# Front of a fused attention and expert kernel: input in two transfers, first projection in parts, fp32 idle products, new orders, averaging matrix written by GpSimd

## The edit

1. The first pair's input comes in two transfers of 256 KB, one on each of two queues, instead of four of 128 KB; the statistics wait for a whole transfer each.
2. `avg` is no longer loaded from HBM: GpSimd writes it with a memset and two `affine_select`, ahead of its own DMA issues.
3. The weights lie in HBM chunk by chunk, so that each of the ten chunk transfers reads one contiguous piece.
4. The high part of the first two weight chunks is made by VectorE (phase P1h, behind G2b) instead of ScalarE.
5. G3x is split into its two images (G3x0, G3x1), and the next pair's statistics can stand between them.
6. The first projection (G3a of pair 0) is issued in parts: all products with `s_h` that are ready come first, those with `s_l` later.
7. `WARM`: 2 + 2 + 5 idle fp32 products of `avg` with itself, ahead of G2a, G2b and G3a, each group behind a wait for `avg`.
8. New `ORDER` lists for TensorE, ScalarE and VectorE over the whole kernel, and a new `FILL` (70 idle bf16 products instead of 67, in other places).

The diff, cut:

```diff
     "tensor": """
-        G2a.0 G2b.0 T1.0 G3a.0 G2a.1 T2.0 G2b.1 G3b.0 G3c.0 G3d.0 G3a.1 G3b.1 T3.0 G3c.1 G3d.1 T6.0 G4q.0 G4k.0 M0.0 M1.0 Mr0.0
...
+        G2a.0 G2b.0 G3a.0 G3b.0 G2a.1 G2b.1 T1.0 G3c.0 G3d.0 T2.0 G3a.1 G3b.1 G3c.1 G3d.1 T3.0 G4k.0 T6.0 G4q.0 M0.0 M1.0 Mr0.0
...
     "vector": """
-        G1.0 G2a.0 G2b.0 P1.0 G3x.0 P2.0 G1.1 T1.0 G2a.1 G3a.0 G2b.1 G3x.1 T2.0 G3b.0 G3c.0 G3d.0 G3n.0 T3.0 G3m.0 G3a.1 G3b.1 T5.0
...
+        G1.0 G2a.0 G2b.0 P1h.0 P1.0 G3x0.0 P2.0 G1.1 G2a.1 G3x1.0 G2b.1 G3a.0 T1.0 G3x0.1 G3x1.1 G3b.0 G3c.0 G3d.0 G3n.0 T2.0 G3m.0
...
-FILL = {("G4q", 1): 2, ("M0", 0): 3, ("Mr0", 0): 10, ("Ws0", 0): 5, ("Ws1", 0): 4, ("Wv1", 0): 5, ("Wt2", 0): 1, ("Wt1", 1): 2, ("Ws3", 1): 1, ("L1t0", 1): 12, ("L1t1", 1): 3, ("LM1b", 0): 1, ("LM1r", 0): 5, ("LM2a", 0): 1, ("LM2b", 0): 2, ("LM1a", 1): 6, ("V10", 0): 1, ("V20", 1): 1, ("E1c", 0): 2}
+FILL = {("M0", 0): 7, ("M1", 0): 2, ("Mr0", 0): 7, ("G4q", 1): 5, ("Ws1", 0): 2, ("M0", 1): 5, ("M1", 1): 2, ("Ws1", 1): 1, ("Wt2", 1): 3, ("Wt1", 1): 1, ("WOt0", 1): 1, ("L2q", 0): 1, ("L2k", 0): 1, ("LM1a", 0): 6, ("LM2a", 0): 2, ("LM2a", 1): 5, ("LM1r", 0): 5, ("LM1b", 1): 6, ("S12", 0): 1, ("LT2", 0): 2, ("LT1", 1): 1, ("S23", 1): 2, ("LT2", 1): 2}
+
+WARM = {("G2a", 0): 2, ("G2b", 0): 2, ("G3a", 0): 5}
...
         @block.sync
-            for img in range(2):
-                sp.dma_start(gn_c[0][:, 1, 256 * img:256 * img + 256], x_chan[0, 1, :, 256 * img:256 * img + 256]).then_inc(x_first[2 + img], 16)
+            sp.dma_start(gn_c[0][:, 1], x_chan[0, 1]).then_inc(x_first[1], 16)
...
-                sp.dma_start(raw[k][:, a:b], w_all[k, :, a:b]).then_inc(w_loaded[n], 16)
+                at_n = P * sum(hi - lo for _, (lo, hi) in W_CHUNKS[:n])
+                sp.dma_start(raw[k][:, a:b], w_all[at_n:at_n + P * (b - a)].rearrange("(p c) -> p c", p=P)).then_inc(w_loaded[n], 16)
...
         @block.gpsimd
+            by_group = avg[:].rearrange("p (g e) -> p g e", e=GROUP)
+            pool.memset(avg[:], 1.0 / GROUP).then_inc(avg_made, 1)
+            pool.wait_ge(avg_made, 1)
+            pool.affine_select(out=by_group, in_=by_group, pattern=[[-GROUP, P // GROUP], [0, GROUP]], compare_op=ALU.is_ge, fill=0.0, base=0, channel_multiplier=1).then_inc(avg_made, 1)
+            pool.wait_ge(avg_made, 2)
+            pool.affine_select(out=by_group, in_=by_group, pattern=[[GROUP, P // GROUP], [0, GROUP]], compare_op=ALU.is_ge, fill=0.0, base=GROUP - 1, channel_multiplier=-1).then_inc(avg_loaded, 16)
...
         @block.scalar
-            for img in range(2):
-                act.dma_start(gn_c[0][:, 0, 256 * img:256 * img + 256], x_chan[0, 0, :, 256 * img:256 * img + 256]).then_inc(x_first[img], 16)
-            act.dma_start(avg[:], c_avg).then_inc(avg_loaded, 16)
+            act.dma_start(gn_c[0][:, 0], x_chan[0, 0]).then_inc(x_first[0], 16)
...
         @block.vector
+                if phase == "P1h":
+
+                    for n in range(2):
+                        k, (a, b) = W_CHUNKS[n]
+                        v.wait_ge(w_loaded[n], 16)
+                        v.tensor_copy(w_h[:, k, a:b], raw[k][:, a:b]).then_inc(w_high[n], 1)
...
         @block.tensor
+                if (phase, i) in WARM:
+                    pe.wait_ge(avg_loaded, 16)
+                for _ in range(WARM.get((phase, i), 0)):
+                    pe.matmul(b[:, 0:P], avg[:], avg[:], start=True, stop=True)
...
+            def first_projection(phase, i):
+
+                qk, v = bank(phase, i)[:, 0:512], bank(phase, i)[:, 512:768]
+                (x_high, x_low), (qk_high, qk_low), (v_high, v_low) = tokens(i, 0, P), weights(W_CQK, W_CV), weights(W_CV, W_CO)
+                for k in range(CT):
+                    wait(pe, S["gn_norm"], at("gn_norm", "G2b", i, k + 1))
+                    pe.wait_ge(w_high[k], 1)
+                    pe.matmul(qk, x_high(k), qk_high(k), start=k == 0, stop=False, skip_group_check=True)
+                for k in range(CT):
+                    pe.wait_ge(w_low[k], 1)
+                    pe.matmul(qk, x_high(k), qk_low(k), start=False, stop=False, skip_group_check=True)
+                for k in range(CT):
+                    pe.wait_ge(w_high[2 + k], 1)
+                    pe.matmul(v, x_high(k), v_high(k), start=k == 0, stop=False, skip_group_check=True)
+                wait(pe, S["xparts"], at("xparts", "G3x0", i, 1))
+                for k in range(CT):
+                    pe.matmul(qk, x_low(k), qk_high(k), start=False, stop=k == CT - 1, skip_group_check=True)
+                for k in range(CT):
+                    pe.matmul(v, x_low(k), v_high(k), start=False, stop=False, skip_group_check=True)
+                for k in range(CT):
+                    pe.wait_ge(w_low[2 + k], 1)
+                    o = pe.matmul(v, x_high(k), v_low(k), start=False, stop=k == CT - 1, skip_group_check=True)
+                o.then_inc(full_of(phase, i), 1)
```

More of the change, by code:

```diff
@@ L73 @@
     "tensor": """
-        G2a.0 G2b.0 T1.0 G3a.0 G2a.1 T2.0 G2b.1 G3b.0 G3c.0 G3d.0 G3a.1 G3b.1 T3.0 G3c.1 G3d.1 T6.0 G4q.0 G4k.0 M0.0 M1.0 Mr0.0
-        G4q.1 Ws1.0 M2.0 G4k.1 Ws0.0 M0.1 M3.0 M1.1 Wv1.0 M2.1 Mr0.1 Mr1.0 B.0 M3.1 Wv0.0 Ws2.0 Ws3.0 Ws0.1 Wt0.0 Mr1.1 Wt1.0 Wv3.0
-        Ws3.1 WOt0.0 Wv2.0 Ws2.1 Wt2.0 Wt3.0 Ws1.1 WOt1.0 WOp0.0 WOp1.0 Wv0.1 Wv1.1 Wv3.1 Wv2.1 Wt1.1 Wt0.1 Wt2.1 Wt3.1 WOt0.1
-        L1t0.0 L1t1.0 WOt1.1 WOp0.1 WOp1.1 L2q.0 L1t0.1 L1t1.1 L2k.0 LM1a.0 LM1b.0 L2q.1 LM1c.0 L2k.1 LM2a.0 LM2b.0 LM1a.1 LM2c.0
@@ L78 @@
[L78 to L81, removed]
@@ L82 @@
-        E2s.1 X7.1
+        G2a.0 G2b.0 G3a.0 G3b.0 G2a.1 G2b.1 T1.0 G3c.0 G3d.0 T2.0 G3a.1 G3b.1 G3c.1 G3d.1 T3.0 G4k.0 T6.0 G4q.0 M0.0 M1.0 Mr0.0
+        G4q.1 Ws1.0 M2.0 G4k.1 M0.1 M3.0 M1.1 Ws0.0 Mr0.1 Wv1.0 Mr1.0 M2.1 Wv0.0 Ws2.0 Ws3.0 B.0 M3.1 Ws0.1 Mr1.1 Wv2.0 Wv3.0 Ws3.1
+        Wt0.0 Wt1.0 Wt2.0 Wt3.0 Ws2.1 WOt0.0 Ws1.1 WOt1.0 WOp0.0 WOp1.0 Wv3.1 Wv2.1 Wv1.1 Wv0.1 Wt3.1 Wt2.1 Wt1.1 Wt0.1 L1t0.0
+        WOt1.1 L1t1.0 WOt0.1 WOp1.1 WOp0.1 L2q.0 L2k.0 L1t0.1 L1t1.1 LM1a.0 LM1b.0 L2q.1 LM1c.0 L2k.1 LM2a.0 LM2b.0 L2v.0 LM1a.1
@@ new lines @@
+        LM1r.0 LM2c.0 LM2a.1 LM1b.1 LM1c.1 L2v.1 S10.0 S11.0 S12.0 LM2b.1 LM2r.0 V10.0 S13.0 V11.0 V12.0 LM1r.1 S20.0 V13.0 S21.0
+        S22.0 V20.0 S23.0 LT1.0 V21.0 LM2c.1 V22.0 V23.0 S10.1 S11.1 LT2.0 S12.1 LM2r.1 LOt1.0 LOt2.0 V10.1 V11.1 S13.1 LOp1.0
+        LOp2.0 S20.1 V12.1 V13.1 S21.1 S22.1 LT1.1 V20.1 S23.1 V21.1 V22.1 E1a1.0 V23.1 E1a0.0 LOt1.1 LT2.1 E1b.0 LOt2.1 LOp1.1
+        E1c.0 LOp2.1 X0.0 X1.0 X2.0 X3.0 E2t.0 E1a0.1 X4.0 E1a1.1 X5.0 E1b.1 X6.0 E1c.1 X0.1 X1.1 X7.0 X2.1 E2s.0 X3.1 E2t.1 X4.1
@@ L83 @@
+        X5.1 X6.1 E2s.1 X7.1
     """,
     "scalar": """
[L85 to L88, removed]
@@ L89 @@
-        LM2r.1 Q2b.0 LOt1.0 S11.1 LOt2.0 Q1a.1 S12.1 S13.1 S20.1 E1n.0 Q1b.1 S21.1 S22.1 E1y.0 S23.1 LOt1.1 Q2a.1 E1a0.0 Q2b.1
-        E1a1.0 E1b.0 E1c.0 LOt2.1 E1n.1 E1y.1 E1a1.1 E1a0.1 E2t.0 E1b.1 E1c.1 E2t.1
+        G2b.0 P2.0 G3a.0 G3b.0 G2b.1 G3c.0 G3d.0 T2.0 G3a.1 G3n.0 G3b.1 T2x.0 G3c.1 G3d.1 G4k.0 G4q.0 G3n.1 G4o.0 Mr0.0 P4.0 G4q.1
+        Ws1.0 G4k.1 P3.0 Ws0.0 Wv1.0 Mr1.0 Mr0.1 Wv0.0 Ws2.0 Ws3.0 P6.0 G4o.1 Ws0.1 Mr1.1 Wv2.0 Wv3.0 Ws3.1 Ws2.1 WOt0.0 WOt1.0
+        Ws1.1 Wv3.1 Wv2.1 Wv1.1 L1n.0 Wv0.1 L1y.0 WOt1.1 L1t1.0 WOt0.1 L1t0.0 L1n.1 L2q.0 L1y.1 L1t0.1 L1t1.1 L2k.0 L2q.1 L2k.1
@@ L91 @@
+        L2o.1 P5.0 L2v.0 L2o.0 LM1r.0 L2v.1 S10.0 S11.0 S12.0 LM2r.0 S13.0 LM1r.1 Q1a.0 S20.0 Q1b.0 S21.0 S22.0 S23.0 Q2a.0 Q2b.0
+        S10.1 S11.1 S12.1 LOt1.0 LOt2.0 LM2r.1 Q1a.1 S13.1 S20.1 Q1b.1 E1n.0 S21.1 S22.1 E1y.0 S23.1 Q2a.1 E1a1.0 Q2b.1 E1a0.0
+        LOt1.1 E1b.0 LOt2.1 E1c.0 E1n.1 E1y.1 E2t.0 E1a0.1 E1a1.1 E1b.1 E1c.1 E2t.1
     """,
     "vector": """
-        G1.0 G2a.0 G2b.0 P1.0 G3x.0 P2.0 G1.1 T1.0 G2a.1 G3a.0 G2b.1 G3x.1 T2.0 G3b.0 G3c.0 G3d.0 G3n.0 T3.0 G3m.0 G3a.1 G3b.1 T5.0
@@ L94 @@
[L94 to L97, removed]
@@ L98 @@
-        E1n.1 X1.0 X2.0 X3.0 E1a1.1 E1a0.1 X4.0 E2l.0 X5.0 X6.0 E1c.1 X0.1 X1.1 X2.1 X3.1 X4.1 E2y.0 X5.1 E2l.1 X7.0 X6.1 E2y.1 X7.1
+        G1.0 G2a.0 G2b.0 P1h.0 P1.0 G3x0.0 P2.0 G1.1 G2a.1 G3x1.0 G2b.1 G3a.0 T1.0 G3x0.1 G3x1.1 G3b.0 G3c.0 G3d.0 G3n.0 T2.0 G3m.0
+        G3a.1 T3.0 G3b.1 G3c.1 G3d.1 T5.0 G4b.0 G3n.1 M0.0 M1.0 G3m.1 G4b.1 M2.0 Ws1.0 M0.1 M3.0 M1.1 Ws0.0 M2.1 Ws2.0 Ws3.0 B.0
+        M3.1 R.0 R.1 Ws0.1 Wt0.0 Wt2.0 Wt3.0 Wt1.0 Ws3.1 WOt0.0 Ws2.1 WOt1.0 Ws1.1 WOp0.0 WOp1.0 L1n.0 Wt3.1 Wt2.1 Wt0.1 Wt1.1
@@ L99 @@
+        WOt1.1 L1t1.0 WOt0.1 L1t0.0 WOp1.1 WOp0.1 L1n.1 L2b.0 L1t1.1 L1t0.1 LM1a.0 LM1b.0 LM1c.0 L2b.1 LM2a.0 LM2b.0 LM1a.1 LM2c.0
+        LM2a.1 LM1b.1 LM1c.1 LM2b.1 LT1y.0 LM2c.1 LT2y.0 LOt1.0 LOt2.0 LOp2.0 LOp1.0 E1n.0 LT1y.1 E1a1.0 E1a0.0 LT2y.1 LOt1.1 LOt2.1
+        LOp1.1 E1c.0 LOp2.1 E1n.1 X0.0 X1.0 X2.0 X3.0 E2l.0 E1a0.1 E1a1.1 X4.0 X5.0 X6.0 E1c.1 X0.1 X1.1 X7.0 X2.1 E2y.0 X3.1 X4.1
+        E2l.1 X5.1 X6.1 E2y.1 X7.1
     """,
@@ L172 @@
     "gn_mean": dict(G1=4), "gn_dev": dict(G2a=1), "gn_seed": dict(G2b=1), "gn_scale": dict(G2b=1),
```

(38 more changed lines are left out.)

## The program it belongs to

```python
x = x + conv(gn(x), ...)      # GroupNorm, then shifted-window attention
t = tokens(x)
t = t + attn(ln(t), ...)      # LayerNorm, then causal attention over the whole image
t = t + ffn(ln(t), ...)       # LayerNorm, 8 experts, the best two gates weighted

def gn(v, G=32, eps=1e-05):   # mean and variance over one image and 8 channels
    g = v.reshape(B, H, W, G, C // G)
    m = jnp.mean(g, axis=(1, 2, 4), keepdims=True)
    s = jnp.var(g, axis=(1, 2, 4), keepdims=True)
    return ((g - m) / jnp.sqrt(s + eps)).reshape(v.shape)

def conv(x, Wq, Wk, Wv, ...): # windows of 8x8 tokens, shifted by 4; q and k normalised
    q, k, v = xw @ Wq.T, xw @ Wk.T, xw @ Wv.T + bv
```

## The kernel as it stood

| | before |
|---|---|
| median of 3 runs | 259.73 us (259.29 to 260.39) |
| profiled execution, its own time | 259.43 us |
| span of the slowest core in it | 257.6 us |
| spans of the 8 cores | 252.2 to 257.6 us |
| mean granted TensorE clock of the cores | 0.920 to 0.953 |
| TensorE busy (share of the span) | 219.7 us (85%) |
| VectorE busy | 157.8 us (61%) |
| ScalarE busy | 115.3 us (45%) |
| GpSimd busy | 21.5 us (8%) |
| idle products in bf16 | 67, 20.9 us busy |

### Its profile

How to read it: one execution, slowest core, us unless ns; L and a number is a source line. 1 busy time by engine, 2 the same in 40 slices (tenths; PEclk the granted TensorE clock), 3 DMA queues, 4 the chain that set the end, 5 groups by cost and what they waited for, 6 DMA issues and landing times. The chain is left out here.

```text
span 257.6 us, 8391 instructions; the slowest of 8 cores (252.2 to 257.6 us)
## 1 busy us (share of the span) xinstructions
PE 219.7 (85%) x3643; PEld 164.1 (64%) x3643; DVE 157.8 (61%) x338; ACT 115.3 (45%) x204; POOL 21.5 (8%) x29
## 2 busy tenths in 40 slices
PE   0379996979768797998988888889998999999994
PEld 0268893555565695965636654567667787788883
DVE  2397679467445464753989831404323688988886
ACT  1438848886143425628333296574785203300000
POOL 6000000213100000000533300000000000000000
PEclk9999998895757868899999988999999999999999
DMA  5989700000000000000000000000000000000022
GB/s 137 272 173 371 221 0 3 3 3 5 3 5 3 5 3 5 0 4 0 3 3 0 3 3 3 3 4 3 3 5 0 3 0 1 0 3 0 0 84 82
DMA packets 6899, 9.11 MB, mean 35 GB/s; under 512 B 1556, under 2 KB 5584, under 8 KB 6608
## 3 DMA queue, kind: packets, MB, share of 16 engines
q1 hardware_dynamic: 6272, 8.23, 11.2%
q10 hardware_dynamic: 432, 0.33, 0.5%
q0 software_dynamic: 160, 0.02, 0.1%
HBM read 7.53 MB, written 1.05 MB: 33 GB/s over the span
## 5 line engine op out<-in xcount | busy, mean ns | idle before, releaser
L918 PE MATMUL ps<-w_h,s_h 128*128 128x512 f32 (+1 forms) x144 | 52.1, 362 | 3.7 <-DVE s_l L751 2.2
L918 PE MATMUL ps<-w_h,s_l 128*128 128x512 f32 (+1 forms) x144 | 50.6, 351 | 0.0
L918 PE MATMUL ps<-w_l,s_h 128*128 128x512 f32 (+1 forms) x144 | 50.4, 350 | 0.0
L842 DVE TENSOR_REDUCE lm<-ps 128x4 bf16<-128x1024 f32 (+1 forms) x24 | 27.7, 1218 | 13.6 <-PE ps L1150 13.6
L918 PEld LDWEIGHTS ps<-w_h,s_h 128*128 128x128 f32 x144 | 28.3, 196 | 9.2 <-DVE s_l L751 2.9
L664 DVE SCALAR_TENSOR_TENSOR res<-ps,gates,res 128x256 f32<-128x256 f32 x64 | 30.7, 483 | 4.1 <-PE ps L918 1.1
L918 PEld LDWEIGHTS ps<-w_l,s_h 128*128 128x128 f32 x144 | 28.3, 197 | 3.3
L918 PEld LDWEIGHTS ps<-w_h,s_l 128*128 128x128 f32 x144 | 28.2, 196 | 3.3
L421 POOL TENSOR_TENSOR w_l<-w_raw,w_h 128x512 fp32r<-128x512 f32 (+1 forms) x14 | 16.6, 1193 | 122.1 <-PE ps L1150 64.7
L580 ACT ACTIVATE probs<-ps 128x768 f32<-128x768 f32 x32 | 23.6, 816 | 5.7 <-PE ps L1185 5.6
L937 PE MATMUL ps<-identb 128*128 128x512 bf16 x67 | 20.9, 436 | 1.1 <-DVE cm L794 0.6
(11 more groups left out here) (182 smaller groups left out, 368.6 us busy)
## 6 DMA issues: line engine op xcount, KB each, us to landing
w_raw<-in_w_all SPq DMA_DIRECT2D x2, 1024.0 KB, 13.1
w_raw<-in_w_all SPq DMA_DIRECT2D x2, 512.0 KB, 9.9
res<-in_x_nat SPq DMA_DIRECT2D x2, 512.0 KB, 11.7
out<-res SPq DMA_DIRECT2D x8, 128.0 KB, 1.8
w_raw<-in_w_all SPq DMA_DIRECT2D x2, 256.0 KB, 6.9
w_raw<-in_w_all SPq DMA_DIRECT2D x4, 128.0 KB, 6.6
fo<-in_x_chan SPq DMA_DIRECT2D x1, 512.0 KB, 8.0
fo<-in_x_chan ACTq DMA_DIRECT2D x2, 128.0 KB, 4.1
```

Source lines behind the costliest of these rows:

```text
L842: v.tensor_reduce(dst, src, AX.X, ALU.max).then_inc(free_of(phase, i, s), 1)
L918: o = pe.matmul(dst, lhs[a](k), rhs[b](k), start=n == 0, stop=n == len(terms) - 1)
```

## On the chip

New time over old: 0.9847, so faster.

The changed kernel takes 256.69 us (median of 10 runs, 254.42 to 259.04) against 260.33 us for the kernel before beside it. The ratio is 0.9847 with a 95% interval of 0.9814 to 0.9880: 1.5% faster. The mean of the eight cores' spans, taken over the runs that enter the ratio (those of before: the ones beside the first experiments), falls from 256.0 to 251.9 us.

The account below looks back on a forecast made before the run. The front was taken as a chain of waits, with throttled stretches behind it. Of a 4.7 us lead (3.5 from the first projection, 1.2 from the gap), 3.5 were kept: 259.7 - 3.5 = 256.2 us, range 252.8 to 259.6.

Parts of the forecast that it names:

- the front's lead: Up to the third projection part: first projection 3.5 us earlier plus a gap of 1.2 gone, 4.7 us; 3.5 us kept.
- let the input decide: First averaging product: with GpSimd writing the matrix, input sets its start; statistics end at 7.2 us, about 1.4 us gained.
- The first projection in parts: First projection: six products run before x's low part; it ends near 15.2 us, 3.5 earlier, and the second follows without gap.
- The third part of the projection: Behind the second projection: waits for the second image's low part, behind the next pair's statistics; 3.5 of 4.7 us kept.
- run at half pace: First projection: twelve products take 4.2 us, the second's 2.15; after idle products the other six take 1.1 us.
- The new orders: Behind the front: they change who waits in two throttled stretches; no gain expected beyond the lead.
- The way to the other side: Two stretches behind the front: granted clock a tenth lower costs 4.5 us, new waits 1, giving 261.7 us; slower 0.11.

Follow-up runs that it names:

- the first experiments: The follow-up runs made first, beginning with the new front and the later orders of before, against the kernel before: ratio 0.9836; the text does not say where they end.

## Afterwards

### Why the forecast sum came out though two of its steps failed

The kernel became 1.5% faster (ratio 0.9847, 256.69 us) where 256.2 us were forecast. **The main cause is the new front, up to the first bias reduction: with it alone, and the later orders of the kernel before, the ratio was 0.9836 (0.9790 to 0.9881), and with the idle fp32 products left out as well it was 0.9845 (0.9801 to 0.9888). The new later orders bring nothing as a sum: alone they made the kernel slower, 1.0085 (1.0049 to 1.0120), and behind the new front they cost 0.3 us of mean span.** That the sum came out so closely is partly luck: the front's lead was to be 3.5 us and was 2.1, and the rest appeared far behind it, in a stage where the forecast expected nothing. Step by step:

- The forecast let the input decide once the matrix is no longer loaded, and put 1.4 us on it. The first half was right: the matrix was ready at 2.1 us and the averaging product now follows the statistics. The size was wrong for the slow cores. With two transfers of 256 KB the input lands at 4.3 us on four cores and at 6.5 to 8.6 us on the other four, so on the profiled core the statistics ended at 8.39 us, not at 7.2, and 0.14 us were gained; the mean of the cores gained 1.8. The cores with late input also reached the end of the projections at 35.1 to 37.1 us, where the others were there by 32.9 us. With the input put back in four transfers, the first averaging product started at 5.5 to 7.5 us on all cores and the ratio was 0.9803 (0.9746 to 0.9859), not distinguishable from the change.
- The first projection in parts was to end 3.5 us earlier and to let the second follow without its gap, 4.7 us in all. Right in mechanism and close in size: on the profiled core it ended 2.5 us earlier, the second began 3.9 us earlier. With the first projection in one piece the mean end of all eight projections went from 33.8 back to 36.0 us (35.9 in the kernel before), and the ratio was 0.9883 (0.9841 to 0.9926).
- The third part of the projection was to wait for the second image's low part, and 3.5 us were to be kept. The wait was named and its size missed: the lead was 1.6 us at the third projection and nothing at the end of the eighth on the profiled core, 2.1 us in the mean of the cores. This is the term of the sum that was too large.
- The first projection was said to run at half pace, and the idle products to give it the full one. This step failed as a reason for the time. They do give the pace: the second projection's products are 0.23 us apart from 16.07 us on, and those of the first projection of the kernel before were 0.43 us apart. But six of the eight cores then show a new stretch at half clock. The windows of core 5 from 18 to 26 us, first of the change, then of the kernel with waits in place of the idle products (columns: stretch, length, busy PE PEld DVE ACT POOL, granted clock, DMA share, GB/s):

```profile
18.00:26.00 8.00, 6.80 (x30) 5.62 (x29) 7.15 (x22) 5.16 (x12) 0.00 (x0) 0.79 0.98 309
18.00:26.00 8.00, 6.79 (x38) 5.66 (x37) 5.57 (x21) 6.14 (x15) 0.00 (x0) 1.00 0.98 301
```

  With the idle products TensorE is at 2.4 GHz early, waits for the next pair's statistics, is granted 1.2 GHz for a part of these 8 us and issues 30 products; without them it is granted 2.4 GHz throughout and issues 38. The mean end of the projections is 33.8 us in both. With the same number of instructions and no work at all the kernel was as fast, 0.9828 (0.9780 to 0.9876), and with products of 4 columns 0.9811 (0.9775 to 0.9847). Take the 36 instructions away too, and the ratio is 0.9976 (0.9938 to 1.0015).

  The trace shows where that is lost: TensorE stops for 0.5 to 2 us, released by nothing in the profile, at fixed counts of its instruction stream that lie multiples of 256 apart (give or take one), and with 36 instructions fewer ahead each stop falls 18 products later in the work. The window stage took 53.4 us in place of 51.4, and such stops in it 12.1 us in place of 10.8. So they make up 1.3 of the 2.0 us that this stage lost; why the stops became longer is not shown. The Trainium skill, "Runtime: NRT & Kernel Launch", section "Instruction fetch mechanics", says that an engine's instructions come in blocks of 256 by DMA and that the cost of a block boundary is mostly hidden. This case's traces agree on the blocks (the stops' spacing; and a queue for instructions that moved 30 packets and 0.49 MB, 16 KB each) and not on the cost: in the stage of small products the stops are not hidden.
- The new orders were to bring no gain beyond the lead. Right as a sum, wrong as a picture. The lead shrank to 1.1 us at the end of the window stage and grew to 4.3 us at the end of the causal stage; with the old later orders it was 3.5 and 4.9 us at the same places. The new ones lengthen the window stage and shorten the causal one. With the idle products missing they cost 2.2 us of mean span.
- The way to the other side was that a denser front lowers the granted clock behind it. For the front it did not happen: with the front alone the granted clock of the stretches from 40 to 65 and from 65 to 95 us was 0.91 and 0.74 (means of the cores), 0.83 and 0.70 before. In the changed kernel the second stretch did fall, to 0.65, and with the later orders alone to 0.60, so that part comes from the orders. It was made up behind: over the whole span the mean granted clock was 0.940 with the change and 0.937 before.

What stays open: the front's own lead is about 2 us of the 4.1 us of mean span that were gained. The rest appears between the window stage and the end of the causal stage, which took 91.3 us instead of 94.4. Seven of the eight cores of the kernel before have a stretch of 3.4 us at half clock there, between 131 and 156 us, and none of the changed kernel; but with the front alone and with the later orders alone it is gone too (one core and none), so what removes it was not found, and its worth was not measured apart. Only the stops of the instruction stream were moved on purpose, in one place. The matrix by GpSimd with the idle products, put into the kernel before, gained 1.0% (0.9897, 0.9851 to 0.9943) with a lead of only 0.3 us at the end of the projections; how much of that is the stream's shift and how much the clock was not separated. The weights in contiguous chunks and the two weight copies moved to VectorE were never taken out alone, so their share in the front is not known.

### What to carry to other kernels

In a kernel with thousands of small products, a change of a few instructions early in TensorE's stream can move the time far behind it: 36 of them were worth 1.5% here with one set of later orders and 0.1% with another. Before a gain is put down to the work of added instructions, run the same number of instructions without work. Count the stops that nothing in the profile releases, stage by stage, and compare them between kernels. On eight cores, look at a wait on every core: when a transfer lands at 4.3 us on one and at 8.6 us on another, the late one decides, and here the late cores were still behind at the end of the kernel.

### What the runs showed of the hardware

- TensorE stood still for 0.5 to 2.3 us between products of 64 columns, released by nothing in the profile, at fixed counts of its instructions: the stops of over 1 us lay multiples of 256 instructions apart (give or take one), at the same counts on at least seven of eight cores, and with 36 instructions removed ahead of them they fell 18 products with their weight loads later. Idle time that nothing in the profile releases was 9.1 us between 45 and 105 us in the kernel before and 10.8 us in the changed one (means of the cores); from 105 to 200 us, where products have 128 to 512 columns, it was 2.0 and 1.6 us, and behind 200 us nothing.
- An fp32 product of 4 columns with a weight load of 128 was hardly cheaper than one of 128 columns: ten passes took 2.27 us against 2.48 us, both before the clock's first rise.
- At a kernel's start products can run at half pace although the window shows a granted clock of 1.00: in the kernel before, where TensorE had done nothing until 8.68 us, products of 512 columns stood 0.43 us apart at 16.4 us and 0.23 us apart from 20.3 us on. 512 columns in 0.43 us are 1.2 GHz. The Trainium skill, "TensorE: Matmul & The Clock Gate", Part 1, says that the engine is throttled by default and that activity releases it; the spacing agrees. At the start of a kernel the spacing has to be read, not the column.
- Two transfers of 256 KB landed at 4.3 to 8.6 us over the eight cores. With four of 128 KB the first statistics started at 3.6 to 4.9 us, and the last transfer had landed by 6.3 us on all of them.
